# Aligning TensorE's instruction stream once a step, and loading the QKV weights in six parts

## What was changed

In iterations of steps 5 to 47, an alignment is put ahead of `take_in(n)` in TensorE's program. It asks the loader to fill in empty instructions until the next instruction stands at place 42 of a block of 128. The load of a layer's QKV weights, one transfer of 1536 KB before, becomes six of 512 columns, with a semaphore for each. Each is issued once its own chunk of `w_new` has been split, two iterations after the steps that split it. The load of `Wo` becomes two transfers, so a layer's other weights come in seven, spread over five iterations where they took three.

```diff
-WLOADS = 6
+WLOADS = 7
+BLOCK, SLOT = 128, 42
...
-        s_wq = sem("s_wq")
+        s_wq = sems("s_wq", WCH)
...
-                if part == 0:
-                    sp.wait_ge(s_w, max(0, l - 1) * 16 * WLOADS)
-                    sp.dma_start(w_o[:, p * PAIRS * P:(p + 1) * PAIRS * P].rearrange("p (a c) -> p a c", a=PAIRS),
-                                 Wo[l * INNER:(l + 1) * INNER, :].rearrange("(a p) c -> p a c", p=P)).then_inc(s_w, 16)
...
+                if part < 2:
+                    half = PAIRS // 2
+                    if part == 0:
+                        sp.wait_ge(s_w, max(0, l - 1) * 16 * WLOADS)
+                    o, r = (p * PAIRS + part * half) * P, l * INNER + part * half * P
+                    sp.dma_start(w_o[:, o:o + half * P].rearrange("p (a c) -> p a c", a=half),
+                                 Wo[r:r + half * P, :].rearrange("(a p) c -> p a c", p=P)).then_inc(s_w, 16)
...
-            def qkv_weights(l):
-                sp.wait_ge(s_wl, l * WCH)
-                sp.dma_start(w_new[:, :], Wqkv[l * P:(l + 1) * P, :]).then_inc(s_wq, 16)
-
-            qkv_weights(0)
+            def qkv_weights(l, c):
+                sp.wait_ge(s_wl, max(0, (l - 1) * WCH + c + 1))
+                w = slice(c * CH, (c + 1) * CH)
+                sp.dma_start(w_new[:, w], Wqkv[l * P:(l + 1) * P, w]).then_inc(s_wq[c], 16)
+
+            for c in range(WCH):
+                qkv_weights(0, c)
...
-                if k < 3:
-                    weights(l, 2 * k)
-                    weights(l, 2 * k + 1)
+                for part in ((0,), (1,), (2,), (3, 4), (5, 6), (), (), ())[k]:
+                    weights(l, part)
...
-                l = n // SEQS + 1
-                if n % SEQS == 0 and 1 < l < DEPTH:
-                    qkv_weights(l)
+                l, c = n // SEQS + 2, n % SEQS - SPLIT_FROM
+                if 0 <= c < WCH and l < DEPTH:
+                    qkv_weights(l, c)
...
-                if live(n - 1):
-                    later_qkv(n - 1)
+                if live(n - 2):
+                    later_qkv(n - 2)
...
             def split_hi(l, c):
-                act.wait_ge(s_wq, 16 * (l + 1))
+                act.wait_ge(s_wq[c], 16 * (l + 1))
...
+            def align_block(n):
+
+                if live(n - DEEP):
+                    t.addr_align(BLOCK, offset=SLOT)
+
...
                 if live(n):
+                    align_block(n)
                     freed((s_hm[2], n - 5),
```

More of the change, by code:

```diff
@@ L284, in weights @@
                 p = l % 2
-                if part == 0:
-                    sp.wait_ge(s_w, max(0, l - 1) * 16 * WLOADS)
-                    sp.dma_start(w_o[:, p * PAIRS * P:(p + 1) * PAIRS * P].rearrange("p (a c) -> p a c", a=PAIRS),
-                                 Wo[l * INNER:(l + 1) * INNER, :].rearrange("(a p) c -> p a c", p=P)).then_inc(s_w, 16)
-                elif part == 1:
+                if part < 2:
[5 more added lines that the diff above has]
+                                 Wo[r:r + half * P, :].rearrange("(a p) c -> p a c", p=P)).then_inc(s_w, 16)
+                elif part == 2:
                     sp.dma_start(w_1[:, p * 2 * HID:(p + 1) * 2 * HID], W1[l * P:(l + 1) * P, :]).then_inc(s_w, 16)
-                elif part < 5:
-                    j = part - 2
+                elif part < 6:
+                    j = part - 3
                     rows = width(j)
@@ L316, in _ @@
                     weights(l, part)
-            qkv_weights(1)
+            for c in range(WCH):
+                qkv_weights(1, c)
             def shifted(n, dst, signal):
```

## The computation

```python
xn = _layernorm(x, axis=-1)
x = x + _L0_attn_ref(xn, W_q, W_k, W_v, b_q, b_k, b_v) + _L0_ffn_ref(xn, Wqkv, ...)

# _L0_ffn_ref: DEPTH 6, HEADS 16, DIM_HEAD 64, WINDOW 32
for i in range(DEPTH):
    x = attn_layer(shift_tokens(x), Wqkv[i], q_scale[i], k_scale[i], Wo[i]) + x
    x = ffn_layer(shift_tokens(x), ln_g[i], ln_b[i], W1[i], b1[i], W2[i], b2[i]) + x

# attn_layer
qkv = x @ Wqkv                       # 128 -> 3 * 1024
q = l2norm(q) * qs                   # k likewise, then rotary on both
out = local_attention(q, k, v)       # windows of 32 queries over 64 keys
return out.reshape(b, n, INNER) @ Wo
# ffn_layer: layernorm, W1 (128 -> 2 * 341), a * gelu(gate), W2 (341 -> 128)
```

## The kernel as it stood

| | before |
|---|---|
| median of 3 runs | 1566.17 us (1564.77 to 1566.23) |
| the profiled execution's own time | 1575.57 us |
| its span | 1573.5 us |
| TensorE matmuls, busy | 1492.3 us (95%) |
| ScalarE, busy | 1383.4 us (88%) |
| VectorE, busy | 1328.2 us (84%) |
| GpSimd, busy | 1240.9 us (79%) |
| chain that ended last | PE 90%, issue 6%, ACT 2%, DVE 2% |

### Profiler output for the unedited kernel

How to read it: one execution, slowest core, us unless ns; L and a number is a source line. 1 busy time by engine, 2 the same in 40 slices (tenths; PEclk the granted TensorE clock), 3 DMA queues, 4 the chain that set the end, 5 groups by cost and what they waited for, 6 DMA issues and landing times.

```text
span 1573.5 us, 66317 instructions
## 1 busy us (share of the span) xinstructions
PE 1492.3 (95%) x26320; PEld 1287.8 (82%) x26320; DVE 1328.2 (84%) x2365; ACT 1383.4 (88%) x2647; POOL 1240.9 (79%) x1213
## 2 busy tenths in 40 slices
PE   7789999999999999999999999999999999999997
PEld 5568888888888878888888888888888888887885
DVE  6789988888898878888888988888888888888873
ACT  4568989899899989899998999999999889898997
POOL 5588888878888868787887888888888888786861
PEclk9899999999999999999999999999999999999997
DMA  5111111211211311121121122121121111111110
GB/s 150 61 35 44 46 39 43 85 34 48 57 49 34 89 33 46 33 75 34 46 83 40 44 57 54 33 86 43 40 67 38 49 34 46 33 50 36 46 50 21
DMA packets 91741, 79.83 MB, mean 51 GB/s; under 512 B 65706, under 2 KB 79022, under 8 KB 90670
## 3 DMA queue, kind: packets, MB, share of 16 engines
q1 hardware_dynamic: 90574, 75.34, 17.9%
q10 hardware_dynamic: 864, 0.26, 0.1%
HBM read 17.91 MB, written 1.05 MB: 12 GB/s over the span
## 4 chain that ended last, share of the span: by engine, by line
PE 90%; issue 6%; ACT 2%; DVE 2%; POOL 0%; DMA 0%; ACTq 0%; DVEq 0%; POOLq 0%
PE bank L1069 72%; PE bank L1179 11%; PE bank L1217 5%; PE bank L1251 1%; PE bank L1149 1%; DVE parts L888 0%; DMA rot<-in_b_v 0%; ACT L605 0%; DVE n L898 0%; POOL rot L453 0%; ACT ot L685 0%; DVE es L929 0%; DVE am L822 0%; POOL w_lo L440 0%; ACT qt L640 0%
## 5 line engine op out<-in xcount | busy, mean ns | idle before, releaser
L453 POOL TENSOR_TENSOR rot<-parts 128x512 f32<-128x512 f32 x384 | 492.7, 1284 | 248.7 <-DVE parts L888 248.5
L888 DVE TENSOR_TENSOR parts<-bank,rtab 128x1024 f32<-128x1024 f32 x384 | 465.9, 1214 | 0.4 <-POOL rot L453 0.3
L464 POOL TENSOR_TENSOR rot<-rot,rnorm 128x512 f32<-128x512 f32 x384 | 390.8, 1045 | 0.4 <-DVE rnorm L914 0.4
L1069 PE MATMUL bank<-w_hi,x_hi 128*128 128x512 f32 x576 | 267.5, 464 | 7.6 <-DVE parts L888 4.0
L898 DVE TENSOR_REDUCE n<-sq 128x8 f32<-128x512 f32 x384 | 255.8, 667 | 20.3 <-ACT sq L616 20.3
L616 ACT ACTIVATE sq<-bank 128x512 f32<-128x512 f32 x384 | 231.1, 602 | 44.7 <-PE bank L1069 37.3
L1069 PE MATMUL bank<-w_lo,x_hi 128*128 128x512 f32 x576 | 229.4, 398 | 2.2 <-issue 2.2
L1069 PE MATMUL bank<-w_hi,x_lo 128*128 128x512 f32 x576 | 229.7, 399 | 0.0
L678 ACT ACTIVATE pz<-bank 64x512 f32<-64x512 f32 x384 | 225.6, 588 | 3.9 <-PE bank L1217 0.4
L1179 PE MATMUL bank<-ident,rot 128*128 128x128 f32 x1536 | 221.5, 277 | 2.2 <-POOL rot L464 2.2
L470 POOL TENSOR_TENSOR es<-es,r 128x512 f32<-128x512 f32 x192 | 200.6, 1046 | 28.4 <-DVE r L940 28.3
(11 more groups left out here) (86 smaller groups left out, 2802.5 us busy)
## 6 DMA issues: line engine op xcount, KB each, us to landing
vb<-v SPq DMA_DIRECT2D x96, 384.0 KB, 4.0
w_new<-in_Wqkv SPq DMA_DIRECT2D x6, 1536.0 KB, 8.2
vb<-v SPq DMA_DIRECT2D x48, 128.0 KB, 2.6
w_o<-in_Wo SPq DMA_DIRECT2D x6, 512.0 KB
xin<-x_tok SPq DMA_DIRECT2D x48, 64.0 KB, 2.1
xs<-x_tok SPq DMA_DIRECT2D x48, 64.0 KB, 2.1
xin<-x_tok SPq DMA_DIRECT2D x48, 56.0 KB, 2.9
xs<-x_tok SPq DMA_DIRECT2D x48, 56.0 KB, 3.0
```

The source lines that it names most:

```text
L453: g.tensor_tensor(rot[:, i * CH:(i + 1) * CH].rearrange(halves, z=2, c=HD), parts[:, b:b + CH].rearrange(halves, z=2, c=HD), parts[:, b + ...
L464: g.tensor_tensor(c, c, over(r, CHH, DH), ALU.mult).then_inc(s_sc[i], 1)
L888: d.tensor_tensor(parts[:, b:b + 2 * CH].rearrange("p (w h c) -> p w h c", w=2, c=DH), heads(bank[QK_BANK[i]][:, :]).unsqueeze(1).to_broad ...
L1069: return t.matmul(o, l, r, start=start, stop=stop, skip_group_check=True)
```

## Measured

Faster: a run takes 1.6% less time than it did.

The changed kernel takes 1540.74 us (median of 4 runs, 1539.28 to 1543.36), the kernel before 1566.2 us on the same chip. The ratio is 0.9841, with a 95% interval of 0.9821 to 0.986: 25.5 us less. The profiled execution took 1543.36 us, with a span of 1541.6 us.

What follows compares the result with a forecast made beforehand. The prediction took TensorE to set the pace at 30.01 us a step, with gaps from instruction fetches. It summed 1566 - 38 (gaps) + 4 (empty instructions) - 1 (split loads) = 1531 us, range 1514 to 1560.

Steps and rivals of the forecast that it cites:

- What bounds the kernel: From 182.91 to 1453.80 us TensorE sets the pace, 30.01 us a step; 40.5 us are lost in 41 steps, nearly all "issue".
- The main cause: Gaps in or just behind TensorE's small score matmuls, 38.0 us in 26, are instruction-block fetches whose borders wander through the step.
- Every step has the gap or none has.: From step 5 on the alignment fixes the borders, so the gap comes in all steps or none; about three in seven had one.
- The way to a slower kernel that the prediction gave: Place 42 puts a border into a score block each step: 64 us lost, 40 us saved, 1590 us; slower had chance 0.12.
- The empty instructions: Up to 127 a step on TensorE; 90 at 5.9 ns would be 23 us over 43 steps unhidden; charged 4 us.
- The gain of 38 us: If place 42 is free of the gap, some 38 us of TensorE's "issue" gaps go.
- The split loads: Splitting the QKV load shortens single bursts; DVE, ScalarE and the weights are not late there, so 1 us gained.

## Review

### Why the prediction was right in sign and range, and where its sum was off

The prediction took 1566 us, less 38 us of gaps, plus 4 us for the empty instructions, less 1 us for the split loads: 1531 us. Measured were 1540.74 us, 25.5 us less than before and not 35.

**What bounds the kernel.** The prediction said that TensorE sets the pace at 30.01 us a step, and that 40.5 us were lost in 41 steps to "issue". The pace held, and so did the 40.5 us. But they are not all "issue": the 38.0 us in 26 gaps are those of the whole run, and three of the gaps, 6.0 us, stand ahead of these 41 steps, where no alignment acts. Within the 41 steps are 21 gaps of 31.4 us. Part of the other 9.1 us is the low clock: four of these gaps, of 2.0 to 2.1 us, were each followed by 3.4 us at the lower level (1.2 GHz). With the change the steps keep to 30.05 us on average, and from step 6 to step 47 the traces give 35.3 us back (1268.4 us before, 1233.1 us after).

**The main cause.** It was put down to fetches of instruction blocks whose borders wander through the step. The trace shows it outright: all 25 gaps over 0.7 us between 84 and 1510 us stand at a multiple of 256 instructions, the size of a fetch (16,384 bytes). The alignment does the work: alone it gave a ratio of 0.9845, against 0.9841 for the whole change, and the split loads alone gave 0.9992. Aligned to place 15 instead of 42, the kernel took 1573.18 us against 1570.4 us before, with a gap of 1.1 to 2.3 us in nearly every second step, each behind a block that was used up in 3.0 us. The main cause of the 25.5 us is thus that no gap is left in the aligned steps: a step of 1152 instructions, begun at place 42, uses up no block in less than some 3.4 us, and no border is reached before the next block is there.

**"Every step has the gap or none has."** Not quite. The alignment is to 128, the fetches come by 256, and a step is 9 x 128. So the steps alternate between two phases, and a bad place brings the gap into every second one. The way to a slower kernel that the prediction gave (1590 us, a gap in each step) is too dark for place 15: that kernel was 2.8 us above the kernel before, a ratio of 1.0017 (0.9998 to 1.0035).

**The empty instructions.** This is the first term that was mis-sized, and in each of its factors. The prediction took 90 a step at 5.9 ns, the rate at which weight loads and matmuls pass, and charged 4 us for all steps. There are 19 a step, at 75 ns each, and these cost nothing, since TensorE has 1.97 us of work queued when they come, by the two first alignments that were measured (at places 42 and 15). The cost fell once: the first alignment took 89, which is 6.7 us, left a gap of 4.73 us, and the clock stood at its lower level (1.2 GHz) for 4.5 us behind it. Those two steps took 65.2 us, against 60.9 us before, where one of them had a gap of 2.2 us that cost 2.5 us; so the first alignment cost about 6.8 us. With the first empty instructions moved into TensorE's wait for the first loads, the ratio fell from 0.9841 to 0.9752. By the traces that is 6.0 us in the two steps at the first alignment, and 5.7 us in steps 1 and 2, where the borders moved and three gaps became one.

**The gain of 38 us.** This is the second term that was mis-sized. It was the sum of all gaps of the run, 6.0 us of them out of reach; as the low clock went with the gaps, the traces still give back 35.3 us from step 6 on. What weighs more is that the number was read from one profiled execution and then taken off the median of others. That execution took 1575.57 us, 9.4 us more than the median of 1566.17 us; after the change the two differ by 2.6 us. The spans differ by 31.9 us; less 9.4 - 2.6 = 6.8 us that makes 25.1 us, and 25.5 us were measured. Some of the 9.4 us are probably gaps that other executions have shorter, and low clock behind them; no second profile of the kernel before shows it. That the long ones vary is seen between profiles: step 38, at the same places, took 34.4 us with a gap of 2.00 us in the kernel before, and 32.5 us with one of 1.74 us in the kernel with only the loads split. In the first the clock then stood at the lower level for 3.4 us, in the second it stayed at the higher. The 19 executions of the kernel before that were measured along with the experiments took 1566.36 to 1578.43 us, so a run of 1575.57 us is within its scatter.

**The split loads.** They were counted at 1 us, and 1 us is within what the runs leave open: nothing by themselves, and two gaps fewer (some 3 us, one profile each) beside the alignment.

### What to carry to other kernels

Where a long unrolled program stands in gaps that no semaphore explains, count its instructions up to each gap: if all counts leave the same remainder by 256, they are most likely block fetches. Then keep borders from falling where the block ahead is used up fastest (here 3.2 us or less), and check that the step's length and the place give a free phase in every step, not in every second. Put the first, long padding where the engine waits anyway: at 75 ns an empty instruction, 89 of them cost 6.8 us at full pace and nothing during a wait. And before taking a loss seen in a profile off a median, compare that profile's own time with the median.

### What the runs showed of the hardware that was not expected

An empty instruction took TensorE's sequencer 75 ns (89 in 6.70 us, 62 in 4.67 us), while weight loads and matmuls of 64 rows passed at 5.9 ns each (224 in 1.32 us).

TensorE had exactly as much work ahead in both cases: 6.70 - 4.73 and 4.67 - 2.70 us are 1.97 us.

A gap of 4.73 us brought the granted clock to its lower level (0.50, 1.2 GHz) for 6.8 us, the last 4.5 of them behind the gap. In the kernel before, four gaps of 2.0 to 2.1 us each brought it there for 3.4 us, while one of 2.22 us at 201.12 us did not. The usual gap of 1.4 us left it at 1.00.

A block of 256 instructions took 0.9 to 1.7 us to fetch (median 1.04 us in the changed kernel), yet a border that was reached 1.4 us after the one before was passed 2.8 to 3.9 us after it. What counted was the start of the transfer: at 26 borders of the kernel before TensorE went on 2.2 to 3.0 us after it, 0.9 to 1.4 us of which were the transfer itself. The trace shows no transfer of this queue in the rest. The transfer in turn began 0.4 to 3.3 us after the border before, and behind one load of 1536 KB it came 5.0 us later than without it. What delays it, and how many blocks are held ahead, was not tried.
